# An attention loop with one more step between rotation and transposes, clearing stores paced by tiles, and shared expert weights loaded first

### Which function is being tuned?

```python
h = tok(x)
h = h + attn0(layernorm(h))
# ffn0: 8 routed experts, two of them for each token, and 2 shared ones for every token
logits = xf @ router_w + router_b
gates = softmax(top2(logits))
routed_out = einsum('etd,te->td', expert_e(xf), gates)   # silu(x@w1) * (x@w3) @ w2
h = h + routed_out + shared_out
# attn1: 2 heads of 128, rotary on the first half of each head, causal
q, k = rope(x @ wq) * DH**-0.5, rope(x @ wk) * DH**-0.5
p = softmax(q @ k.T - 1e30 * (i < j))
h = h + concat(p @ v) @ wo
h = h + ffn1(layernorm(h))      # a block with 4-bit weights and 8 experts of its own
```

### What was edited?

The rotation's result now has three buffers, and transposes, scores, probabilities and output all come one step later; the order of the stages within a step is another on each engine; the clearing stores are issued as tiles reach the loop; the weights of the two shared experts are loaded and split ahead of those of the eight routed ones. The function's buffers move within memory to make room.

```diff
-    XN, VB, SB = 4, 6, 4
+    XN, VB, SB, QB = 4, 7, 4, 3
...
-        a_first, a_last = -GATHER_AHEAD, TILES + 8
+        a_first, a_last = -GATHER_AHEAD, TILES + 9
...
-            order += [(n, t) for n, t in (("ax", i), ("at", i - 2), ("as", i - 3), ("ap", i - 5), ("aq", i - 1), ("av", i - 1),
-                                          ("ao", i - 6), ("ay", i - 7)) if live(t)]
+            order += [(n, t) for n, t in (("ax", i), ("as", i - 4), ("ao", i - 7), ("ap", i - 6), ("at", i - 3), ("aq", i - 1),
+                                          ("av", i - 1), ("ay", i - 8)) if live(t)]
...
 # SyncE: the first loads
-                for j in range(3):
-                    ew.load(sp, j, bk, a)
                 sp.dma_start(str_[:, :, :], ...)      # router
                 for i, n in enumerate(("w1", "w3")):
-                    sp.dma_start(st13[:, i, 0:R, :, :], ...).then_inc(loaded, 16)
                     sp.dma_start(st13[:, i, R:E, :, :], ...).then_inc(loaded, 16)
-                sp.dma_start(st2[:, 0:R, :], ...).then_inc(loaded, 16)
                 sp.dma_start(st2[:, R:E, :], ...).then_inc(loaded, 16)
                 pl.load(sp, a)
-                sp.wait_ge(w_done, 2)
+                for i, n in enumerate(("w1", "w3")):
+                    sp.dma_start(st13[:, i, 0:R, :, :], ...).then_inc(routed_loaded, 16)
+                sp.dma_start(st2[:, 0:R, :], ...).then_inc(routed_loaded, 16)
+                for j in range(3):
+                    ew.load(sp, j, bk, a)
+                sp.wait_ge(routed_w_done, 2)
...
 # SyncE: beside the attention loop
-                for j in range(first_later, ew.STEPS + 2):
-                    weights(j)
+                clears = 0
+                for i in range(a_first, a_last):
+                    if later_step(i)[1] == 0:
+                        weights(later_step(i)[0])
+                    if live(i):
+                        full(sp, "ax", i)
+                        for t in range(clears, (i + 1) * MTILES // TILES):
+                            sp.dma_start(a["rows_in"][t * MT:(t + 1) * MT, :]..., zero[:, :]).then_inc(cleared, 16)
+                        clears = (i + 1) * MTILES // TILES
                 sp.wait_ge(ew.s_small.sem, ew.s_small.value(E1 - 1, 11))
                 sp.dma_start(a["scales"], ...)
-                for t in range(MTILES):
-                    sp.dma_start(a["rows_in"][t * MT:(t + 1) * MT, :]..., zero[:, :]).then_inc(cleared, 16)
...
 # ScalarE: shared weights first, the routed ones in chunk 0, behind split(0, s)
-                act.wait_ge(loaded, 6 * 16)
-                nc.scalar.activation(flat(w13h[:, :, :, :, :]), flat(st13), ACT.Copy, scale=WS).then_inc(wh_done, 1)
+                act.wait_ge(loaded, 3 * 16)
+                nc.scalar.activation(flat(w13h[:, :, shared, :, :]), flat(st13[:, :, shared, :, :]), ACT.Copy, scale=WS)...
...
+                        if k == 0:
+                            act.wait_ge(routed_loaded, 3 * 16)
+                            nc.scalar.activation(flat(w13h[:, :, routed, :, :]), ...)
+                            nc.scalar.activation(flat3(w2h[:, routed, :]), ...)
...
 # VectorE: the same split; the routed low halves in chunk 0, ahead of ew.vector(dve, 1, n, bk)
+                        if k == 0:
+                            dve.wait_ge(routed_wh_done, 2)
+                            v.scalar_tensor_tensor(flat(w13l[:, :, routed, :, :]), ...)
+                            v.scalar_tensor_tensor(flat3(w2l[:, routed, :]), ...)
...
+                pe.wait_ge(routed_w_done, 2)       # TensorE, ahead of the routed experts' tiles
```

More of the change, by code:

```diff
@@ L1370, in cut @@
             return x[:, at:at + n * bufs].rearrange("p (b n) -> p b n", b=bufs)
-        qk = cut(old13h, 0, 2 * NH * DH, 2).rearrange("p b (h n) -> p b h n", h=2 * NH)
-        tc = cut(old13h, 1024, 4 * NH * ROT, 2).rearrange("p b (h n) -> p b h n", h=2 * NH)
-        ts = cut(old13h, 1536, 4 * NH * ROT, 2).rearrange("p b (h n) -> p b h n", h=2 * NH)
+        qk = cut(old13h, 0, 2 * NH * DH, QB).rearrange("p b (h n) -> p b h n", h=2 * NH)
+        tc = cut(old13l, 1024, 4 * NH * ROT, QB).rearrange("p b (h n) -> p b h n", h=2 * NH)
+        ts = cut(old13l, 1792, 4 * NH * ROT, QB).rearrange("p b (h n) -> p b h n", h=2 * NH)
         axh = cut(old13h, 2048, KD * P // 2, 2).bitcast(F16).rearrange("p b (k t) -> p b k t", k=KD)
@@ L1377, in ffn0_attn1 @@
         qt = cut(old13l, 0, 2 * NH * P, 2).rearrange("p b (h n) -> p b h n", h=2 * NH)
-        av = cut(old13l, 1024, NH * DH, VB)
+        av = cut(flat_xn, XN * D, NH * DH, VB)
         sc = cut(old2h, 0, NH * P, SB).rearrange("p b (h n) -> p b h n", h=NH)
@@ L1408, in ffn0_attn1 @@
         wh_done = core.sem("f0_wh_done")
+        routed_loaded = core.sem("f0_routed_weights_loaded")
+        routed_wh_done = core.sem("f0_routed_wh_done")
+        routed_w_done = core.sem("f0_routed_w_done")
         w_done = core.sem("f0_w_done")
@@ L1444, in flat @@
         def flat(x):
-            return x.rearrange("p w e k n -> p (w e k n)")
+            return x.rearrange("p w e k n -> p w (e k n)")
+        shared, routed = slice(R, E), slice(0, R)
         def flat3(x):
@@ L1481, in _ @@
                 for i, n in enumerate(("w1", "w3")):
-                    sp.dma_start(st13[:, i, 0:R, :, :], a["L0_ffn_routed_" + n].rearrange("e (k p) n -> p e k n", p=P))\
-                        .then_inc(loaded, 16)
                     sp.dma_start(st13[:, i, R:E, :, :], a["L0_ffn_shared_" + n].rearrange("e (k p) n -> p e k n", p=P))\
                         .then_inc(loaded, 16)
-                sp.dma_start(st2[:, 0:R, :], a["L0_ffn_routed_w2"].rearrange("e p n -> p e n")).then_inc(loaded, 16)
                 sp.dma_start(st2[:, R:E, :], a["L0_ffn_shared_w2"].rearrange("e p n -> p e n")).then_inc(loaded, 16)
                 pl.load(sp, a)
-                sp.wait_ge(w_done, 2)
+                for i, n in enumerate(("w1", "w3")):
+                    sp.dma_start(st13[:, i, 0:R, :, :], a["L0_ffn_routed_" + n].rearrange("e (k p) n -> p e k n", p=P))\
+                        .then_inc(routed_loaded, 16)
+                sp.dma_start(st2[:, 0:R, :], a["L0_ffn_routed_w2"].rearrange("e p n -> p e n")).then_inc(routed_loaded, 16)
+                for j in range(3):
+                    ew.load(sp, j, bk, a)
+                sp.wait_ge(routed_w_done, 2)
                 def weights(j):
@@ L1533, in _ @@
                     dma(sp, d_yo, t, YO)
-                for j in range(first_later, ew.STEPS + 2):
-                    weights(j)
+                clears = 0
[5 more added lines that the diff above has]
+                        for t in range(clears, (i + 1) * MTILES // TILES):
+                            sp.dma_start(a["rows_in"][t * MT:(t + 1) * MT, :].rearrange("(p b) d -> p (b d)", b=2), zero[:, :])\
+                                .then_inc(cleared, 16)
+                        clears = (i + 1) * MTILES // TILES
                 sp.wait_ge(ew.s_small.sem, ew.s_small.value(E1 - 1, 11))
                 sp.dma_start(a["scales"], ew.kept[:, :, :].rearrange("p e f -> p (e f)")).then_inc(ew.s_kept, 16)
-                for t in range(MTILES):
-                    sp.dma_start(a["rows_in"][t * MT:(t + 1) * MT, :].rearrange("(p b) d -> p (b d)", b=2), zero[:, :])\
-                        .then_inc(cleared, 16)
                 sp.wait_ge(cleared, 16 * MTILES)
@@ L1585, in _ @@
                 for i in range(a_first, a_last):
-                    t = i - 4
+                    t = i - 5
                     if live(t):
@@ L1590, in _ @@
                                                 rc[:, t % 2, :].unsqueeze(2).to_broadcast([P, NH, P]), ALU.mult).then_inc(s_pr.sem, 1)
-                    if i % U == 2 and live(i + 2):
-                        rstd(CHUNKS + (i + 2) // U)
                     t = i + GATHER_AHEAD
@@ L1603, in _ @@
                         out(pool, "aq", t)
-                        x = qk[:, t % 2, :, :]
-                        nc.gpsimd.tensor_tensor(ts[:, t % 2, :, 0:ROT], x[:, :, ROT:2 * ROT],
+                        x = qk[:, t % QB, :, :]
+                        nc.gpsimd.tensor_tensor(ts[:, t % QB, :, 0:ROT], x[:, :, ROT:2 * ROT],
                                                 rot[:, 1, 0:ROT].unsqueeze(1).to_broadcast([P, 2 * NH, ROT]), ALU.mult).then_inc(s_ts.sem, 1)
-                        nc.gpsimd.tensor_tensor(ts[:, t % 2, :, ROT:2 * ROT], x[:, :, 0:ROT],
+                        nc.gpsimd.tensor_tensor(ts[:, t % QB, :, ROT:2 * ROT], x[:, :, 0:ROT],
                                                 rot[:, 2, 0:ROT].unsqueeze(1).to_broadcast([P, 2 * NH, ROT]), ALU.mult).then_inc(s_ts.sem, 1)
-                        nc.gpsimd.tensor_tensor(tc[:, t % 2, :, :], x[:, :, 0:2 * ROT],
+                        nc.gpsimd.tensor_tensor(tc[:, t % QB, :, :], x[:, :, 0:2 * ROT],
```

(84 more changed lines are left out.)

### Where does the old version spend its time?

How to read it: one execution, slowest core, us unless ns; L and a number is a source line. 1 busy time by engine, 2 the same in 40 slices (tenths; PEclk the granted TensorE clock), 3 DMA queues, 4 the chain that set the end, 5 groups by cost and what they waited for, 6 DMA issues and landing times. The chain is left out here.

```text
span 2551.3 us, 51047 instructions
## 1 busy us (share of the span) xinstructions
PE 1751.8 (69%) x16952; PEld 1336.8 (52%) x16953; DVE 1496.4 (59%) x3138; ACT 1261.0 (49%) x3129; POOL 1377.9 (54%) x1546
## 2 busy tenths in 40 slices
PE   3889983555547736675168888888207999999950
PEld 1567663333336624454036666666106888888840
DVE  3678761888976575563668888887302333333333
ACT  2577651466646735554236666666003444444420
POOL 5566452286744487751147887787372333333346
PEclk9899997767768868898579999999558999999975
DMA  3765643313445621104200000000227211111135
GB/s 118 189 171 155 172 105 110 103 62 113 164 160 192 198 90 34 66 17 164 75 7 1 1 1 1 1 1 1 103 99 286 77 41 37 37 41 41 33 127 154
DMA packets 150402, 226.43 MB, mean 89 GB/s; under 512 B 78288, under 2 KB 105168, under 8 KB 143696
## 3 DMA queue, kind: packets, MB, share of 16 engines
q1 hardware_dynamic: 125168, 165.87, 20.2%
q0 software_dynamic: 13824, 37.77, 4.6%
q10 hardware_dynamic: 11232, 20.45, 2.5%
HBM read 114.15 MB, written 109.90 MB: 88 GB/s over the span
## 5 line engine op out<-in xcount | busy, mean ns | idle before, releaser
L2804 POOL TENSOR_TENSOR ex_ul<-ex_u,ex_uh 128x256 f16<-128x256 f32 x273 | 183.3, 671 | 365.7 <-ACT ex_uh L2843 365.7
L2893 DVE SCALAR_TENSOR_TENSOR ex_u<-ex_silu,ex_scales,bank 128x256 f32<-128x256 f32 x273 | 131.1, 480 | 233.2 <-ACT ex_silu L2838 172.9
L988 POOL TENSOR_SCALAR ew_stage<-ew_stage,ew_lowest,ew_highest 128x128 f32<-128x128 f32 x216 | 189.5, 886 | 41.2 <-ACT ew_stage L980 30.6
L2843 ACT CAST ex_uh<-ex_u 128x256 f16<-128x256 f32 x273 | 110.7, 405 | 204.4 <-DVE ex_u L2893 192.9
L219 PE MATMUL bank<-ex_weights,ex_uh 128*128 x546 | 149.0, 273 | 23.7 <-POOL ex_ul L2804 23.6
L2838 ACT ACTIVATE ex_silu<-bank,ex_scales 128x256 f32<-128x256 f32 x273 | 129.3, 474 | 67.9 <-PE bank L221 65.7
L2957 PE MATMUL bank<-ex_xh,ex_weights 128*128 128x256 f16 x546 | 149.8, 274 | 8.4 <-SPq L2794 6.0
L2294 POOL TENSOR_TENSOR b_sin_part<-b_qkv,b_cos_sin 128x128 f32<-128x128 f32 (+1 forms) x128 | 135.2, 1076 | 28.7 <-ACT b_qkv L2353 26.2
L2958 PE MATMUL bank<-ex_xl,ex_weights 128*128 128x256 f16 x546 | 149.4, 274 | 0.0
L221 PE MATMUL bank<-ex_xh,ex_weights 128*128 128x256 f16 x546 | 149.4, 274 | 0.0
L220 PE MATMUL bank<-ex_xl,ex_weights 128*128 128x256 f16 x546 | 149.4, 274 | 0.0
(11 more groups left out here) (440 smaller groups left out, 6322.7 us busy)
## 6 DMA issues: line engine op xcount, KB each, us to landing
qr<-a_qr SPq DMA_DIRECT2D x32, 1024.0 KB, 4.8
ew_stage<-in_L_ffn_w SPq DMA_DIRECT2D x24, 896.0 KB, 6.1
wx<-ew_turned SPq DMA_DIRECT2D x8, 2240.0 KB, 10.4
ex_weights<-wx SPq DMA_DIRECT2D x8, 2240.0 KB, 8.6
a_srel<-qr SPq DMA_DIRECT2D x64, 256.0 KB, 4.8
f_xn<-routed_rows SPq DMA_DIRECT2D x39, 256.0 KB, 3.0
expert_rows_out<-f_silu_and_u SPq DMA_DIRECT2D x39, 256.0 KB, 2.3
expert_rows_in<-f_zero_rows SPq DMA_DIRECT2D x39, 256.0 KB, 3.1
```

The costliest lines, as they stand in the source:

```text
L988: self.core.nc.gpsimd.tensor_scalar(x, x, self.col(self.lo, j)[:, g:g + 1], self.col(self.hi, j)[:, g:g + 1], ALU.max, ALU.min).then_inc(s ...
L2804: nc.gpsimd.tensor_tensor(ul[:, j % SL, :], uu[:, j % SL, :], uh[:, j % SL, :], ALU.subtract)\
L2893: nc.vector.scalar_tensor_tensor(uu[:, j % SL, :], sil[:, j % SL, :], sc[:, j // FB, FB + j % FB:FB + j % FB + 1], bk.tile(("p", j))[:, MT ...
```

### How fast was the old version?

| | |
|---|---|
| median of three runs | 2548.23 us |
| profiled execution, its own time | 2553.08 us |
| its span | 2551.3 us |
| granted TensorE clock, mean | 0.859 |
| PE, DVE, ACT, POOL busy over the span | 69%, 59%, 49%, 54% |
| 448 to 704 us (router, shared experts): DVE busy, four stretches | 25.63 and 27.34 of 32.00; 58.59 of 64.00 in the last |
| 1024 to 1088 us (attention loop): PE, DVE, ACT, POOL busy of 64.00 | 43.80, 37.14, 37.28, 45.76 |
| 1088 to 1152 us (the same, later): PE, DVE, ACT, POOL busy of 64.00 | 46.87, 39.72, 35.29, 32.47 |
| DMA share in these two stretches | 0.20 and 0.05 |
| DMA share from 1180 to 1216 us | 0.88, at 334 GB/s |
| one step of the loop: VectorE's add at L1871 starts at | 1043.05 and next at 1050.73 us |
| GpSimd in one step: a gather's issue (L1598) | 1.08 and 0.94 us |

### What happened to the run time?

Faster: a run takes 3.7% less time than it did.

The changed kernel takes 2456.36 us (median of four runs, 2448.1 to 2458.63) against 2548.05 us before, now also the median of four runs: a ratio of 0.9629, 95% interval 0.9601 to 0.9657, or 91.7 us less. The profiled execution has a span of 2455.8 us at a mean granted clock of 0.870.

What follows compares the result with a forecast made beforehand. Separate bounds: VectorE waiting for weight casts at the front and clearing stores at the end, a dependency chain in the attention loop. Gains 20 + 22 + 32 = 74 us, so 2474 us, range 2446 to 2508.

Steps and rivals of the forecast that it cites:

- The extra step: Attention loop: one more step between rotation and transposes, with the reciprocal first, breaks the chain; costs 4 us for the step.
- the chain: Attention loop: a step's rotation, transposes, scores, maximum and reciprocal follow each other, so no engine fills the 7.7 us step.
- The reciprocal first: Attention loop: computing the reciprocal first helps break the chain for which GpSimd waited 72.7 us in 26 steps.
- The size of the loop's gain: Attention loop: about 1 us from each of 23 steps with gathers, 1.5 from nine without, less 4: about 32 us.
- The bound that is left: Attention loop: GpSimd with two gathers bounds steps at roughly 6.5 us; after the gathers TensorE at about 5.3 us.
- Steps without gathers: Attention loop after the gathers end: 1.5 us won in each of nine steps, TensorE left bounding at about 5.3 us.
- The front: Start of the phase: shared experts' weights ready some 28 us earlier, 6.6 us paid in the first chunk; net about 20.
- The end: End of the phase: clearing stores issued per tile remove most of VectorE's 23.1 us wait; gain about 22 us.
- The way to the other side: Attention loop: late copy of q and k delays GpSimd's rotation, 2 us a step over 32 tiles: 2574 us; slower 0.03.

### Why was the prediction right, and where a step was wrong?

The prediction said 2474 us, 2446 to 2508, by 20 us at the front, 22 at the end and 32 in the loop. Measured were 2456.36 us, by 19.4, 18.7 and 54.4 us in the profiles. The direction and the three places were right; the loop's gain was counted 22 us too small, and the range was wide enough to take that in.

**Main cause of the outcome.** The order of the stages within a step of the attention loop. In the kernel before, VectorE computed the reciprocal of the row sums behind rotation, mask and maximum, and TensorE computed scores behind transposes that waited for the rotation; GpSimd, the engine with most to do in the steps with gathers, stood still for that reciprocal 84.3 us over 32 steps. With shared weights first and paced stores but the old loop the kernel took 2504.84 us, and GpSimd waited 85.5 us; with the new order as well and without the extra step it took 2455.02 us, and the wait was 14.6 us. The other 40 us or so of the 91.7 came from the front and the end.

**The extra step, the step of the prediction that failed.** It was said to break the chain together with the earlier reciprocal. On top of the new order it changes nothing that the medians show (2456.36 us with it, 2455.02 without; in one profile of each the loop was 217.6 and 221.7 us, so a few us are possible), and with the old order it brings 19.4 us. TensorE's wait for the rotation, counted as part of the chain, did not set the step's length: it was 37.9 us with the extra step and the old order, where the loop took 249.5 us, and 38.1 us with the new order and no extra step, where it took 221.7. The chain that counted led to GpSimd.

**The reciprocal first.** Right in its mechanism: moved alone in the old loop it gave 27.0 us. But it isn't the only cure. With the reciprocal left behind the maximum and all other orders new (no extra step), the kernel took 2460.38 us, against 2455.02 with the reciprocal first. The two ways overlap; how much of the rest belongs to TensorE's order and how much to ScalarE's or GpSimd's was not taken apart.

**The size of the loop's gain.** This is the term that was mis-sized. About 1 us was counted for each of 23 steps with gathers, 23 us; 42.4 came, 1.93 us in each of 22. In those 22 steps GpSimd's waits for the reciprocal were, before (923.9 to 1113.1 us) and after (901.9 to 1048.7 us):

```profile
POOL f_w2h L1589 <- DVE a_rsum L1852: 41.3, 19, 5.3
```

```profile
POOL f_w2h L1600 <- DVE a_rsum L1859: 4.5, 3, 2.3
```

So this wait is 36.8 us shorter, 1.7 us a step. GpSimd's own busy time fell as well, from 135.57 to 128.32 us, and 2.1 us of wait for the copy of q and k came on top; together that is the 42.4 us but for about half a microsecond. The prediction came to 1 us because it set 6.5 us against a step of 7.7 us that was read off a single one. GpSimd's timeline of the kernel before (start, us, instruction, idle before) shows what that left out:

```profile
988.39 0.77 POOL L1589 TENSOR_TENSOR f_w2h<-f_w2h,a_rsum 128x256 f32<-128x256 f32 x1 [0.87 <-DVE a_rsum L1852]
...
995.88 0.77 POOL L1589 TENSOR_TENSOR f_w2h<-f_w2h,a_rsum 128x256 f32<-128x256 f32 x1 [0.87 <-DVE a_rsum L1852]
...
1006.02 0.78 POOL L1589 TENSOR_TENSOR f_w2h<-f_w2h,a_rsum 128x256 f32<-128x256 f32 x1 [5.28 <-DVE a_rsum L1852]
```

One step is 7.5 us with 0.87 us of wait, the next 10.1 us with 5.28. VectorE's timeline of the same kernel has the first reason, weight work of the last block ahead of the rotation:

```profile
999.13 2.47 DVE L995 TENSOR_SCALAR ew_stage<-ew_stage,ew_lowest,ew_highest 128x128 f32<-128x128 f32 x5
1001.51 1.08 DVE L1004 SCALAR_TENSOR_TENSOR ew_stage<-ew_stage,ew_scaled_by 128x896 f32<-128x896 f32 x1
1002.51 0.42 DVE L1835 TENSOR_TENSOR f_w13h<-f_w13h 128x256 f32<-128x256 f32 x1
...
1004.99 0.42 DVE L1844 SCALAR_TENSOR_TENSOR f_w2h<-bank,a_mask 128x256 f32<-128x256 f32 x1 [1.72 <-PE bank L1988]
1005.45 0.42 DVE L1848 TENSOR_REDUCE a_minus_max<-f_w2h 128x2 f32<-128x256 f32 x1
1005.78 0.15 DVE L1852 RECIPROCAL a_rsum<-a_sum 128x2 f32<-128x2 f32 x1
```

GpSimd's parts of the rotation were ready at 1000.74 us, and VectorE began it at 1002.51: 1.8 us. The rest came on TensorE, whose transposes of this step and the one before it were:

```profile
993.71 0.66 PE L1981 MATMUL bank<-ident,f_w13h 128*128 128x128 f32 x4 [1.78 <-DVE f_w13h L1835]
...
1002.99 1.11 PE L1981 MATMUL bank<-ident,f_w13h 128*128 128x128 f32 x4 [3.57 <-DVE f_w13h L1835]
```

Behind the longer wait of 3.57 us they took 1.11 us and not 0.66, and the granted clock was 0.73 from 1000 to 1006 us, after 1.00 from 992.5 to 1000; from the transposes to GpSimd's start it took 0.9 us longer.

So the mean step with gathers was 8.6 us (189.2/22), and 6.7 us after. After the change the same pieces of work (2.35 and 1.61 us) stood in front of a reciprocal too, and GpSimd waited 1.10 us for it:

```profile
965.92 0.71 POOL L1600 TENSOR_TENSOR f_w2h<-f_w2h,a_rsum 128x256 f32<-128x256 f32 x1 [1.10 <-DVE a_rsum L1859]
```

**The bound that is left.** 6.5 us a step was forecast for GpSimd with its two gathers; 6.7 were measured, of which its busy time and the issue of its gathers make 6.3 (128.3 and 10.1 us over 22 steps). With one of the two gathers left out the 22 steps took 131.9 us, and 145.5 to the same point with both: 0.6 us a step, where a gather occupies GpSimd for about 1 us and 0.2 to 0.3 us of issue. So GpSimd bounds these steps, but only just: with one gather less it waits for the copy of q and k, 16.1 us in place of 2.1. That a gather costs the engine this, although its data come later, can be read from its records: 0.99 us at the median, and 2.9 us to landing. The Trainium skill, page Perfetto Trace Analysis, section DMA Instruction — SWDGE (GPSIMD), says that such a record ends when the engine has written its descriptors, not when the data have moved; the trace agrees with that order of times.

**Steps without gathers.** 9.5 us net were counted (1.5 us won in each of nine, 4 given back for the extra step); 12.0 came. The same nine steps, from one of VectorE's last adds to another, took 60.7 us before (1122.16 to 1182.87) and 47.8 after (1058.70 to 1106.46), 5.3 us each as forecast. The 4 us did not show: from there to the loop's last add it took 13.0 and 13.1 us.

**The front.** With the shared experts' weights first, 28 us earlier and 6.6 us paid back in the first chunk were expected. VectorE ended the split of the weights it needs first 28.9 us earlier in the phase (9.5 us behind its start, not 38.4), and the routed experts' part took 6.68 us; of the 22.2 us between, 19.4 were left at the end of the stretch, and where the other 2.8 went was not traced.

**The end.** With the clearing stores paced, 22 us were expected, 18.7 came: 4.8 us between the last add and the next phase's first instruction remain, 4.3 of them VectorE's wait at the barrier between the phases, most of which had been counted as gain.

**The way to the other side.** The prediction named one way to a slower kernel: the copy of q and k, now behind the exponentials on ScalarE, makes GpSimd's rotation late in every step. It did make it late, by 28.3 us over the loop, but 26.1 of them fell into the steps without gathers, where TensorE is busy 90% of the time, and only 2.1 into the 22 steps where GpSimd bounds. Over the loop it took the place of 84.3 us of wait for the reciprocal, of which 13.9 were left.

### What carries over to other kernels?

In a loop over a pipeline, look for the engine with the most to do and the instruction it waits for, and then move that instruction ahead of whatever it doesn't need, on each engine that leads to it; a deeper pipeline may bring nothing on top. A long wait of another engine can stay: TensorE's for the rotation was the same 38 us in loops of 249.5 and 221.7 us. The length of a step is to be taken as the mean over many steps: work of another kind that stood in the queue only in some steps, and the lower clock behind it, made one of them 2.6 us longer than its neighbour.

### What did the runs show of the hardware?

TensorE's granted clock rose with the shorter step though nothing of its own work was taken away (1163 matmul records in the loop in both profiles): from 0.85 to 0.91 in the steps with gathers and from 0.96 to 0.99 in those without, means between the two levels of 1.2 GHz (0.50) and 2.4 GHz (1.00). The matmuls of the loop were busy for 189.9 us before and 168.7 us after. What the engine did before was the same work with shorter waits between, 34.3 and not 52.9 us for the rotation. How much of the loop's gain is this clock was not taken apart. The Trainium skill, page TensorE: Matmul & The Clock Gate, section Part 1: The HAM clock gate, says that the clock follows how busy TensorE has been; the trace agrees in direction.

Of the 39 clearing stores of 256 KB, 28 were issued in the 22 steps with gathers (DMA share 0.33 in place of 0.15). They didn't make a gather land later in any way that counts: 2.9 us at the median against 2.8.
